# Statistics stage of a quantized transformer layer: x in pairs on the SyncE queue, weights in 1 MB pieces

### Which function is being tuned?

```python
x = x + attention(layernorm(x), Wq, Wk, Wv) @ Wo      # one causal head, d_k = 128
h = layernorm(x)
gate = silu(bitlinear(h, w_gate))                     # w_gate, w_up: [4096, 1024]
up = bitlinear(h, w_up)
x = x + bitlinear(gate * up, w_down)                  # w_down: [1024, 4096]

def weight_quant(w):
    scale = 1.0 / clip(mean(abs(w)), 1e-5)            # needs the whole weight first
    return clip(round(w * scale), -1, 1) / scale
def act_quant(x):
    scale = 127.0 / clip(max(abs(x), axis=-1), 1e-5)
    return clip(round(x * scale), -128, 127) / scale
def bitlinear(x, w): return act_quant(x) @ weight_quant(w).T
```

### Which lines change?

In stage 0 the x loads go from GpSimd's queue to SyncE's, in pairs of tiles with one semaphore count for a pair. Two pair buffers of 1 MB (the two halves of `x2_st`, and memory of `qres`) take the place of three of 512 KB. Gate and up are read in 32 pieces of 1 MB into two buffers (`wst2` and memory of `kres`) instead of 64 pieces of 512 KB into four, one piece for each tile instead of two. In stage 1 the x loads go to SyncE too, and the down weight's pieces have two buffers instead of four. The columns of partial sums are renumbered for the fewer pieces.

```diff
--- before.py
+++ after.py
@@ -84,6 +84,7 @@
     x_st = [x2_st[:, 0:D], x2_st[:, D:2 * D]]
     ln_scr = sb("ln_scr", [128, D], F32)
     x3 = [x2_st[:, 0:D], x2_st[:, D:2 * D], ln_scr]
+    xpair = [x2_st, qres.bitcast(F32)[:, 0:2048]]
     nqh_sb = sb("nqh_sb", [128, INNER], BF16)
     nqt_sb = sb("nqt_sb", [128, INNER], BF16)
     st = sb("st_cols", [128, 32], F32)
@@ -168,49 +169,65 @@
     s_sqa = [0] * NT
     t_tr = [0] * NT
 
-    def emit_xload_p0(i):
-        par = i % 3
+    def emit_xload_p0pair(k):
+        par = k % 2
         w = []
-        if i >= 3:
-            w += [('V', v_s1p0[i - 3]), ('S', s_sqa[i - 3])]
-        v = sc.op('g', (lambda i=i, par=par: (lambda e: e.dma_start(
-            out=x3[par], in_=x_d[i * 128:(i + 1) * 128, :])))(), waits=w, inc='DGX%d' % par, n=16)
-        dg_x0[i] = ('DGX%d' % par, v)
+        if k >= 2:
+            w += [('V', v_s1p0[2 * k - 3]), ('S', s_sqa[2 * k - 3])]
+        buf = xpair[par]
+        sc.op('q', (lambda k=k, buf=buf: (lambda e: e.dma_start(
+            out=buf[:, 0:1024], in_=x_d[2 * k * 128:(2 * k + 1) * 128, :])))(),
+            waits=w, inc='DQN%d' % par, n=16)
+        v = sc.op('q', (lambda k=k, buf=buf: (lambda e: e.dma_start(
+            out=buf[:, 1024:2048], in_=x_d[(2 * k + 1) * 128:(2 * k + 2) * 128, :])))(),
+            inc='DQN%d' % par, n=16)
+        dg_x0[2 * k] = ('DQN%d' % par, v)
+        dg_x0[2 * k + 1] = ('DQN%d' % par, v)
 
     def emit_xload_p1p(i):
         par = i % 3
         if i >= 3:
             w = [('S', s_lastx[i - 3])]
+        elif i < 2:
+            w = [('V', v_s1p0[NT - 4 + i]), ('S', s_sqa[NT - 4 + i])]
         else:
-            w = [('V', v_s1p0[NT - 3 + i]), ('S', s_sqa[NT - 3 + i])]
-        v = sc.op('g', (lambda i=i, par=par: (lambda e: e.dma_start(
+            w = []
+        v = sc.op('q', (lambda i=i, par=par: (lambda e: e.dma_start(
             out=x3[par], in_=x_d[i * 128:(i + 1) * 128, :])))(), waits=w, inc='DPX%d' % par, n=16)
         dg_x1p[i] = ('DPX%d' % par, v)
 
     wpieces = []
     for wi, wd_ap in ((0, wgt_d), (1, wut_d)):
         for c in range(HC):
-            for hh in range(4):
-                wpieces.append((wi, wd_ap[c * 128:(c + 1) * 128, hh * 1024:(hh + 1) * 1024], 1024))
+            for hh in range(2):
+                wpieces.append((wi, wd_ap[c * 128:(c + 1) * 128, hh * 2048:(hh + 1) * 2048], 2048))
     for p in range(OC):
         wpieces.append((2, wdt_d[p * 128:(p + 1) * 128, :], 1024))
 
     dq_p1w = [None] * len(wpieces)
     s_abs = [None] * len(wpieces)
-    w1stages = [wst2[:, 0:1024], wst2[:, 1024:2048],
-                nqh_sb.bitcast(F32)[:, 512:1536], nqt_sb.bitcast(F32)[:, 512:1536]]
+    w1stages = [wst2, kres.bitcast(F32)[:, 0:2048]]
+    wdstages = [nqh_sb.bitcast(F32)[:, 512:1536], nqt_sb.bitcast(F32)[:, 512:1536]]
     w2stages = [x2_st, wst2,
                 nqh_sb.bitcast(F32)[:, 0:2048], nqt_sb.bitcast(F32)[:, 0:2048]]
     w2sems = ['DQW0', 'DQW1', 'DQW2', 'DQW3']
 
     def emit_w1_piece(idx):
         wi, src, wid = wpieces[idx]
-        par = idx % 4
-        dstap = w1stages[par][:, 0:wid]
-        w = [s_abs[idx - 4]] if idx >= 4 else []
+        if wi < 2:
+            par = idx % 2
+            dstap = w1stages[par][:, 0:wid]
+            semn = 'DQW%d' % par
+            w = [s_abs[idx - 2]] if idx >= 2 else []
+        else:
+            j = idx - 32
+            par = j % 2
+            dstap = wdstages[par][:, 0:wid]
+            semn = 'DQW%d' % (2 + par)
+            w = [s_abs[idx - 2]] if j >= 2 else []
         v = sc.op('q', (lambda src=src, dstap=dstap: (lambda e: e.dma_start(out=dstap, in_=src)))(),
-                  waits=w, inc='DQW%d' % par, n=16)
-        dq_p1w[idx] = ('DQW%d' % par, v)
+                  waits=w, inc=semn, n=16)
+        dq_p1w[idx] = (semn, v)
         col = wsums[:, idx:idx + 1]
         if idx % 2 == 0:
             s_abs[idx] = ('S', sc.op('s', (lambda dstap=dstap, col=col: (lambda e: e.activation(
@@ -266,23 +283,20 @@
 
     v_scale_done = [0]
     w1_next = 0
-    emit_xload_p0(0)
-    emit_xload_p0(1)
-    emit_xload_p0(2)
+    emit_xload_p0pair(0)
+    emit_xload_p0pair(1)
     for i in range(NT):
-        par = i % 3
-        xs = x3[par]
+        xs = xpair[(i // 2) % 2][:, (i % 2) * 1024:(i % 2 + 1) * 1024]
         v_s1p0[i] = sc.op('v', (lambda xs=xs, i=i: (lambda e: e.reduce_sum(
             p0s1[:, i:i + 1], xs, axis=AX)))(), waits=[dg_x0[i]], inc='V')
         sw = [dg_x0[i], ('V', v_s1p0[i])]
         s_sqa[i] = sc.op('s', (lambda xs=xs, i=i: (lambda e: e.activation(
             xs, xs, AF.Square, accum_out=p0sq[:, i:i + 1])))(), waits=sw, inc='S')
-        if i + 3 < NT:
-            emit_xload_p0(i + 3)
-        for _ in range(2):
-            if w1_next < len(wpieces):
-                emit_w1_piece(w1_next)
-                w1_next += 1
+        if i % 2 == 1 and i // 2 + 2 < NT // 2:
+            emit_xload_p0pair(i // 2 + 2)
+        if w1_next < 32:
+            emit_w1_piece(w1_next)
+            w1_next += 1
     sc.op('v', lambda e: e.drain())
     vv = sc.op('v', lambda e: e.tensor_scalar(m_all, p0s1, INV_D, None, ALU.mult),
                waits=[('S', s_sqa[NT - 1])], inc='V')
@@ -320,18 +334,19 @@
     while w1_next < len(wpieces):
         emit_w1_piece(w1_next)
         w1_next += 1
+    del xpair
     v_vones = sc.op('v', lambda e: e.memset(vres[:, 128::129], 1.0), inc='V')
     p1_V = sc.cnt['V']; p1_S = sc.cnt['S']; p1_T = sc.cnt['T']
 
     def emit_scales():
         vsd = 0
-        wcols = [wsums[:, 0:32], wsums[:, 32:64], wsums[:, 64:96]]
-        wlast = [s_abs[31], s_abs[63], s_abs[95]]
+        wcols = [wsums[:, 0:16], wsums[:, 16:32], wsums[:, 32:64]]
+        wlast = [s_abs[15], s_abs[31], s_abs[63]]
         for wi in range(3):
             cols = wcols[wi]
             tot_col = st[:, 28:29]
             vv = sc.op('v', (lambda cols=cols, tot_col=tot_col: (lambda e: e.reduce_sum(
-                tot_col, cols, axis=AX)))(), waits=[wlast[wi], s_abs[30 + 32 * wi], ('S', p1_S)], inc='V')
+                tot_col, cols, axis=AX)))(), waits=[wlast[wi], ('S', p1_S), ('V', p1_V)], inc='V')
             tt = sc.op('t', (lambda tot_col=tot_col: (lambda e: e.matmul(
                 pb[0][0:1, 0:1], tot_col, ones_c, start=True, stop=True)))(),
                 waits=[('V', vv), ('V', v_evA[0]), ('V', v_evA[1])], inc='T')
```

### What did one profiled run look like?

One profiled execution on the slowest core, in us unless ns is written; L12 is line 12 of the kernel. 1 busy time (PEld: TensorE's weight loads), 2 busy tenths in 40 slices (PEclk: granted clock), 3 DMA queues, 4 the chain that ended last, 5 costly groups with the idle time before them and its releaser, 6 DMA issues.

```text
span 2745.2 us, 25175 instructions; the slowest of 8 cores (2715.9 to 2745.2 us)
## 1 busy us (share of the span) xinstructions
PE 1692.1 (62%) x9479; PEld 880.0 (32%) x9618; DVE 938.7 (34%) x1374; ACT 807.6 (29%) x766; POOL 67.5 (2%) x138
## 2 busy tenths in 40 slices
PE   0005552212322287787777777777778775999999
PEld 0004442211210133333333333333333332444444
DVE  3442225531127534344343343343443430111111
ACT  2432225643432233333333333333333321000000
POOL 1110000000001000000000000000000000000000
PEclk9999999555665599999999999999999997999999
DMA  8994446743338500010110011011011016444443
GB/s 234 293 285 153 153 124 217 226 156 106 105 120 281 191 31 31 39 46 31 39 47 35 35 46 41 29 47 47 24 47 47 16 53 222 154 149 151 153 148 121
DMA packets 79208, 306.85 MB, mean 112 GB/s; under 512 B 11376, under 2 KB 13424, under 8 KB 66800
## 3 DMA queue, kind: packets, MB, share of 16 engines
q1 hardware_dynamic: 42416, 177.29, 20.8%
q10 hardware_dynamic: 19584, 76.55, 6.9%
q0 software_dynamic: 17088, 51.39, 6.4%
HBM read 229.70 MB, written 76.55 MB: 112 GB/s over the span
## 4 chain that ended last, share of the span: by engine, by line
PE 58%; DMA 13%; DVE 12%; ACT 8%; issue 7%; DVEq 2%; POOL 1%; ACTq 0%; SPq 0%; POOLq 0%
PE pb L777 18%; PE pb L770 17%; PE pb L916 16%; DMA wdqh<-wdq_st 5%; DMA nqt_sb<-wut 3%; DVE h_sb L789 3%; ACT kres L787 3%; DMA nqt_sb<-wgt 2%; DVE st_cols L794 1%; ACT nqh_sb L310 1%; ACT wdq_st L397 1%; DMA x_st<-x 1%; PE pb L239 1%; PE pb L481 1%; PE pb L249 1%
## 5 line engine op out<-in xcount | busy, mean ns | idle before, releaser
L770 PE MATMUL pb<-wgq,qres 128*128 128x512 bf16 x1952 | 771.8, 395 | 254.2 <-DVE qres L753 251.4
L777 PE MATMUL pb<-wuq,qres 128*128 128x512 bf16 x2048 | 807.4, 394 | 43.3 <-DVE h_sb L789 38.4
L916 PE MATMUL pb<-wdq_sb,nqt_in 128*128 128x512 bf16 x2007 | 441.8, 380 | 25.5 <-DMA nqt_in<-nqh 23.2
L789 DVE SCALAR_TENSOR_TENSOR h_sb<-pb,st_cols,kres 128x1024 f32<-128x1024 f32 x128 | 164.3, 1283 | 738.2 <-ACT kres L787 738.2
L770 PEld LDWEIGHTS pb<-wgq,qres 128*128 128x128 bf16 x2048 | 206.9, 101 | 551.8 <-issue 333.1
L787 ACT ACTIVATE kres<-pb,st_cols 128x1024 f32<-128x1024 f32 x128 | 142.6, 1114 | 497.3 <-PE pb L777 334.8
L777 PEld LDWEIGHTS pb<-wuq,qres 128*128 128x128 bf16 x2048 | 205.9, 101 | 254.2 <-issue 35.1
L916 PEld LDWEIGHTS pb<-wdq_sb,nqt_in 128*128 128x128 bf16 x2048 | 200.6, 98 | 266.4 <-issue 25.9
L481 PE MATMUL pb<-qres,kres 128*128 128x128 bf16 x528 | 51.0, 255 | 242.6 <-ACT pt L499 228.3
L239 PE MATMUL pb<-ident_sb,nqh_sb 128*128 128x128 bf16 x256 | 32.4, 306 | 268.0 <-ACT nqh_sb L310 268.0
L847 ACT ACTIVATE nqh_sb<-h_sb,konst 128x4096 bf16<-128x4096 f32 x32 | 118.6, 3708 | 215.0 <-DVE h_sb L845 215.0
(11 more groups left out here) (156 smaller groups left out, 1389.0 us busy)
## 6 DMA issues: line engine op xcount, KB each, us to landing
nqh<-nqt_sb ACTq DMA_DIRECT2D x32, 1024.0 KB, 3.9
nqt_in<-nqh SPq DMA_DIRECT2D x32, 1024.0 KB, 6.0
x_st<-x POOLq DMA_DIRECT2D x60, 512.0 KB, 6.1
x_st<-x1h SPq DMA_DIRECT2D x32, 512.0 KB, 3.3
x_in<-x1h SPq DMA_DIRECT2D x32, 512.0 KB, 7.2
y<-out_sb ACTq DMA_DIRECT2D x32, 512.0 KB, 7.3
wstage<-wdt SPq DMA_DIRECT2D x24, 512.0 KB, 4.2
ln_scr<-x POOLq DMA_DIRECT2D x20, 512.0 KB, 7.3
```

The source lines that it names most:

```text
L770: tt = sc.op('t', (lambda c=c, o0=o0, gb=gb, half=half, par=par: (lambda e: e.matmul(gb[:, half * 512:(half + 1) * 512], xqTb[par][:, c * ...
L777: tt = sc.op('t', (lambda c=c, o0=o0, ub=ub, half=half, par=par: (lambda e: e.matmul(ub[:, half * 512:(half + 1) * 512], xqTb[par][:, c * ...
L789: v_stt_q[(i, qtr)] = sc.op('v', (lambda qtr=qtr, ub=ub, i=i: (lambda e: e.scalar_tensor_tensor(h_sb[:, qtr * 1024:(qtr + 1) * 1024], ub, ...
L916: tt = sc.op('t', (lambda c=c, half=half, par=par: (lambda e: e.matmul(dps[par][:, half * 512:(half + 1) * 512], nqt_in[par][:, c * 128:(c ...
```

### How long did it take before?

| | us |
|---|---|
| median of 3 executions | 2745.07 (2743.71 to 2753.57) |
| profiled execution, its time | 2746.73 |
| its span on the slowest core (core 6) | 2745.2 |
| spans of the 8 cores | 2715.9 to 2745.2 |
| busy: PE, DVE, ACT, POOL | 1692.1, 938.7, 807.6, 67.5 |
| last sum of stage 0 complete | 189.6 |

### What did the forecast say?

The prediction took transfers to bound the first stage, with DMA engines 95% busy, and SyncE's waits to stall it after the change. Sum: 2745 + 72 - 6 + 6 = 2817; it predicted 2816 us, 8 in 10 between 2783 and 2842.

### Faster or slower?

Change in run time: +2.4%.

The changed kernel takes 2809.21 us in the median (its fastest execution took 2807.79), against 2743.26 us for the kernel before in the same comparison: 1.0241 times the time, 95% interval 1.0225 to 1.0258, so 66 us slower.

The account below looks back on a forecast made before the run.

Parts of the forecast that it names:

- the mechanism: Statistics stage: SyncE stands still until the Square behind the preceding weight piece's Abs, by when nothing is left in flight.
- the largest term: Statistics of x and absolute sums of gate and up: stage ends near 262 us instead of 189.6, 72 us later.
- The cycle: Statistics stage, from the issue of an x pair: two tiles and two pieces take 16.6 us, thirteen cycles 216.
- The transfer term: Each statistics-stage cycle: x pair and first weight piece, 2.1 MB at 325 GB/s, take 6.45 us after 2.1 us latency.
- Start and tail: Statistics stage outside the thirteen cycles: 20 us at the start, 26 us for the tail of the last pieces.
- the next stage finds its x loaded: Stage after the statistics: its x is already loaded when it begins, minus 6.4 us.
- down-weight pieces would arrive late for ScalarE: Stage 1: pieces requested behind x loads land about half a microsecond late in half of 32 iterations, plus 6 us.
- The forecast's other side: Statistics stage: SyncE's waits hidden, larger transfers at 325 GB/s, 50.3 MB in 155 us, kernel about 2720 us; chance of faster 0.05.
- the claim that the kernel before kept its DMA engines 95% busy only because it had two queues: Statistics stage before the change: GpSimd's x and SyncE's weight queues keep four weight and three x buffers in flight, 291 GB/s.

### Why was the prediction right?

The forecast was 2816 us, slower, within 2783 to 2842; the measured median is 2809.2. The direction, the mechanism and the largest term, 72 us lost in the statistics stage (stage 0), held; that this term came out so exactly is in part luck, as shown below.

**Main cause.** The x loads and the weight loads were put into one list, SyncE's, which is taken strictly in order. The request for the next pair of x tiles waits for a Square that stands behind the Abs of the weight piece just requested on ScalarE, and the next weight request, whose buffer is free, stands behind that pair. So nothing is in flight while ScalarE finishes: in one cycle of 15.3 us (127.9 to 143.2 us) the DMA engines moved nothing from 139.0 us on. Their busy share in stage 0 fell from 0.95 to 0.55, and on the slowest core the stage ends at 263.2 us instead of 189.6. That is 73.6 us more; on the median of the 8 cores it is 69 (257.4 against 188.6). The spans of the slowest cores grew by 61.5 us (2745.2 to 2806.7), and by the medians of all executions the kernel is 66 us slower. Three runs show that it is the order. With the odd weight piece requested ahead of the pair and nothing else changed, the kernel took 2755.3 us. With the pairs requested from GpSimd again it took 2734.8 us, level with the kernel before. With four weight buffers and the same order it still took 2803.6 us.

**The cycle.** Forecast: 16.6 us for two tiles and two pieces, made of 8.6 us until the first piece has landed and 7.8 us of sums, Squares and Abs, and the semaphores. Measured on one cycle: 7.7 and 7.7, together 15.3 us. Over the 13 cycles from the first such request at 24.5 us to the last at 236.3 the mean is (236.3 - 24.5) / 13 = 16.3 us: the early ones took up to 19 us (43.6 to 62.1 is 18.5 us), and the later ones were shorter than forecast. The transfer term was mis-sized, because one rate was taken for all cycles: 325 GB/s, the rate of a later stretch in which the DMA engines were full. In the changed kernel they moved 278 GB/s at a busy share of 0.95 in the first cycle (26 to 36 us) and 425 GB/s, again fully busy, in the cycle measured (131 to 137 us). On the other seven cores the mean cycle was 15.5 to 16.0 us.

**Start and tail.** Forecast 20 and 26 us, measured 24.5 and 26.9. Neither forecast came with a working. The start was mis-sized, and this nearly cancels the shorter cycles: the stage's end was forecast near 262 us and came at 263.2. That is luck in part, and it holds for the last core only; the others finished between 251.4 and 259.3 us.

**Stage 1.** That the next stage finds its x loaded was right: from the end of stage 0 to the first normalization it was 9.0 us and is 2.6, so 6.4 less, as forecast. That down-weight pieces would arrive late for ScalarE and cost 6 us was right in kind: ScalarE waits 5.8 us for them in all, and not at all before. The pattern was another, though: six waits of up to 1.2 us, where the forecast had half a microsecond in 16 iterations, which makes 8 us and not the 6 it added. And the stage grew only from 223.5 us (198.6 to 422.1) to 225.5 us (265.8 to 491.3), by 2. The forecast took the wait for a loss in full; by these two numbers not all of it lengthened the stage.

**Not forecast.** Attention with quantization took 565.0 us instead of 569.9, and the stretch after the last gate and up tile 480.2 instead of 483.0. In the other five runs the first of these took 564.2 to 567.8 us, whether or not the x loads of stage 1 had been moved, so it isn't to be put down to the change; the cause is open.

**Rivals.** The forecast's other side, that SyncE's waits would be hidden and larger transfers on one queue would gain, needed requests ahead of the waits. It exists: with four weight buffers and requests two pieces ahead, all on SyncE, the kernel took 2719.9 us, 0.7% less than the kernel before. A single queue is therefore not the limit. The forecast opened with the claim that the kernel before kept its DMA engines 95% busy only because it had two queues. With that kernel's order of requests this is borne out: with the x loads of stage 0 moved to SyncE and nothing else changed, the share fell to 0.40 and the kernel took 2886.8 us. Of a single queue as such it isn't true: with the requests ahead, SyncE's alone kept the engines 98 to 100% busy. By the Trainium skill, page "DMA: Bandwidth & Descriptors", section "Rules for kernel authors", spreading DMAs over several issuing engines gains no bandwidth, since all run on the same 16 DMA engines. The trace agrees: 339 GB/s from SyncE alone, with four weight buffers, against 317 GB/s with the pairs on GpSimd and two. The second issuing engine had another use here: its list could stand still without stopping the other. The same page, section "Anatomy of one DMA — SWDGE (gpsimd) path", says that a wait on a semaphore is made by the issuing sequencer, before the DMA is handed over; the timeline agrees, with 13.6 us between SyncE's last request of a cycle (ending at 129.6) and the next at 143.2.

### What carries over to other kernels?

Before two streams of loads are merged into one issuing engine's list, write down for each request what it waits for, and what that engine's list holds in front of it: a request whose wait depends on the load just issued drains the pipeline once in each cycle, here with two weight buffers and with four alike. Order the list by when requests become ready, and issue ahead of the waits: with one 1 MB piece in flight at the wait 54 of the 66 us came back, and with requests two pieces ahead the kernel became faster than it had been. More buffers alone gave 6 us (2803.6 against 2809.2), and 89 us together with the requests ahead (2719.9). Larger transfers soften a wait that can't be avoided, because it then comes once for more bytes: with single x tiles and 512 KB pieces on SyncE the loss was 148.5 us, with pairs and 1 MB pieces 66. When DMA share, VectorE and ScalarE all fall together after a change to loads, look at the issuing engine's requests in the timeline first.

### What did the runs show of the hardware that was not expected?

The bytes moved while a DMA engine counts as busy (GB/s divided by busy share, 100 to 150 us) was not one fixed rate. With 512 KB pieces it was 291 / 0.95 = 306 GB/s in the kernel before and 136 / 0.40 = 340 in the kernel with x on SyncE alone; with 1 MB pieces, whose rows are 8 KB instead of 4 KB in each partition, it was 339 / 1.00 = 339 with requests ahead, 317 / 0.93 = 341 with the pairs on GpSimd, and 216 / 0.55 = 393 in the changed kernel. So with the x loads on GpSimd in both, 341 stands against 306 when the engines were nearly full, a tenth more; the size of the pieces and the buffers of both streams differ between these two. The Trainium skill, page "Perfetto Trace Analysis", section "DMA Optimizations", says that larger DMAs use the HBM's bandwidth better, and gives a step from 2 KB to 4 KB or 8 KB as its example. The direction agrees, but no run here changes the size alone. Within the changed kernel, with all sizes the same, the figure moved further: 278 / 0.95 = 293 from 26 to 36 us and 425 / 1.02 = 417 from 131 to 137 us. What moves it, the other cores' transfers for instance, wasn't tried, and the cause is open.

With x requested from SyncE, VectorE's first sum of stage 0 starts at 14.7 us in the changed kernel instead of 25.8; before, the first x loads stood behind the four attention weights in GpSimd's list. With the pairs on GpSimd again it started at 25.8 us, and with single tiles on SyncE at 7.5. Whether the place in the list or the kind of queue makes the difference wasn't separated.
